# One group's hi-word finish moved from ScalarE to GpSimd in an 8-core one-hot pooling kernel

## The chip, the cores and the metric

The kernel runs on all 8 cores of one Trainium2 chip, each core with 128 of the 1024 batch rows and no traffic between cores. The metric is the device time of the slowest core, in microseconds; lower is better. The engines of a core are TensorE (PE, with its weight loads as PEld), VectorE (DVE), ScalarE (ACT), GpSimd (POOL) and SyncE (SP), which issues the loads.

## The reference

For each of 1024 users there are 200 history ids (0 means "no item") and 50 retrieved ids, over a table of 12,500 embeddings of 512 float32 numbers.

```
mask      = sequence_ids != 0
gathered  = item_embeddings[clip(sequence_ids - 1, 0)]
pooled    = sum(where(mask, gathered, 0)) / max(mask.sum(), 1)
user_rep  = pooled @ W_rec.T + b_rec
retrieved = item_embeddings[retrieved_indices].mean(axis=1)
gate      = sigmoid(concat(user_rep, retrieved) @ gate_W.T + gate_b)
fused     = gate * user_rep + (1 - gate) * retrieved
logits    = fused @ proj_W.T + proj_b            # 1024 x 12500
```

## The kernel before

There is no gather. Each core first counts, for each of its 128 rows, how often each item occurs (a histogram of 98 tiles of 128 items), and then multiplies the counts with the whole embedding table, which streams through SBUF once. The histogram is made by TensorE: an id is split into a low part (7 bits, one of 128) and a high part (one of 98), both are written as one-hot vectors in fp8, and for every row the product of the two one-hot matrices, over the row's ids, is its 128 x 98 count table. History ids weigh 1, retrieved ids 256, so that one table holds both counts, one in each byte.

A one-hot vector is made two fp8 values to a 16-bit word and in two steps. The compare (`compare_hi` L509, `compare_lo` L519) XORs a ramp with the id, on VectorE. The finish turns the result into the fp8 one or into zero by a multiply and an add: `lo_onehots` (L535, VectorE) for the low words, and for the high words `hi_onehots`, which exists twice, on ScalarE as a Relu (L343) and on VectorE as a multiply-add (L528). The finish works in place.

The 128 rows are cut into seven groups, numbered 0 to 6 in the code, of 24, 24, 24, 24, 16, 8 and 8 rows (`GROUP_ROWS`). The high words of a 24-row group are 128 x 2352, its low words 128 x 3072. Four buffers (`ONEHOTS`) are used in turn, so group 4 takes that of group 0. `ACT_GROUPS` says whose high words ScalarE finishes: 0, 1, 2, 3 and 5. VectorE finishes those of 4 and 6.

Each engine has its own instruction stream, and semaphores order them:

- VectorE does `compare_hi(0)`, and then for each group g `compare_lo(g)`, `hi_onehots(g)` where it is its own, `compare_hi(g + 1)` and `lo_onehots(g)`. After the groups come one `split_low` (L549) and the first `hist_weight` (L543), which waits until all tables have been taken.
- ScalarE does for each group g `hi_onehots(g)` where it is its own, and then takes the tables of group g - 1 out of PSUM (`take_table`, L326). A table has 8 rows, there are 16 of them and three PSUM slots.
- TensorE (`make_tables`, L662) waits for the group's low words and for its high words, and for a free PSUM slot; two small matmuls make each row's table. Before group 0 there are 31 filler matmuls (`keep_busy`, L705), behind groups 0, 1 and 2 four each, and three at the end. Then come the sums over the embedding table (L673), eight matmuls for each of 49 units.
- GpSimd writes the row numbers, ones and ramps at the start (L304 to L311) and then has nothing more to do. It issues no DMA.
- SyncE loads the units of the embedding table and of the projection weights, in order, each as soon as its buffer is free; nothing of the change lies in its stream.

After the embedding table come the small matmuls of user and gate and then the projection (L788, L789, L792) with its stores.

Of the kernel before, what the change touches and what calls it, by code (L numbers as in the profile page):

```python
# [6 lines left out]
ALU = mybir.AluOpType  # L7
# [30 lines left out]
GROUPS, G = len(GROUP_ROWS), max(GROUP_ROWS)  # L38
ONEHOTS = 4

ACT_GROUPS = (0, 1, 2, 3, 5)

TABLE_ROWS = 8
TABLE_SPANS = [(g, r, min(r + TABLE_ROWS, GROUP_FIRST[g] + GROUP_ROWS[g]))
# [49 lines left out]
def group_tables(g):  # L94

    return [i for i in range(TABLES) if TABLE_SPANS[i][0] == g]


def act_fixes(g):

    return sum(h <= g for h in ACT_GROUPS)


def block_cols(n):
# [28 lines left out]
def build(nc, ids, emb, w_rec, b_rec, w_gate, b_gate, w_proj, b_proj, out):  # L133
    bias_dram = nc.dram_tensor("bias_dram", (3, BIAS_P * BIAS_N), BF16, kind="Internal").ap()
    with ExitStack() as ctx:
        def sb(name, shape, dt, stack=ctx):
            return stack.enter_context(nc.sbuf_tensor(name, shape, dt))

        def sem(name):
            return ctx.enter_context(nc.semaphore(name))  # L140
# [16 lines left out]
        word_factor = sb("word_factor", [P, 1], F32)  # L157
        word_shift = sb("word_shift", [P, 1], F32)
# [5 lines left out]
        with ExitStack() as early:  # L164
            lo_word = sb("lo_word", [P, ONEHOTS, 2 * G, LO_WORDS], U16, early)
            hi_word = sb("hi_word", [P, ONEHOTS, 2 * G // SIDE, HI_WORDS, SIDE], U16, early)
# [50 lines left out]
        def cols_of(g):  # L217
            return slice(2 * GROUP_FIRST[g], 2 * (GROUP_FIRST[g] + GROUP_ROWS[g]))

        def sets_of(g):  # L220

            return 2 * GROUP_ROWS[g] // SIDE
# [16 lines left out]
        mask_ready = sem("mask_ready")  # L239
        lo_split = sem("lo_split")  # L240
        lo_spread = sem("lo_spread")
        hi_compared = sem("hi_compared")
        lo_compared = sem("lo_compared")
        late_hi_ready = sem("late_hi_ready")
# [32 lines left out]
        @block.sync  # L277
        def _(sp):
            def load_unit(u):
                before = raw_before(u)  # L280
                if before is not None:

                    sp.wait_ge(low_ready, before + 1)
                elif raw_slot(u) >= RAW:

                    sp.wait_ge(unit_used, 1)
                src = emb[u] if u < E_UNITS else w_proj[u - E_UNITS]
                sp.dma_start(raw_of(u)[:, 0:width(u)], src[:, 0:width(u)]).then_inc(raw_loaded[raw_slot(u)], 16)

            sp.dma_start(raw_ids[:, :], ids).then_inc(ids_loaded, 16)  # L290
            for step in load_order():
                if step == "gate":
                    sp.dma_start(wgate_sb[:, :, :], w_gate).then_inc(weights_loaded, 16)
                    sp.dma_start(wrec_sb[:, :, :], w_rec).then_inc(weights_loaded, 16)
                else:
                    load_unit(step)
                    if step == RAW - 1:
                        sp.dma_start(brec_sb[:, :], b_rec).then_inc(small_loaded, 16)
                        sp.dma_start(bgate_sb[:, :], b_gate).then_inc(small_loaded, 16)
                        sp.dma_start(bias_sb[0:BIAS_P, :], b_proj).then_inc(small_loaded, 16)  # L300

        @block.gpsimd
        def _(pool):
# [6 lines left out]
                .then_inc(ramps_ready, 1)  # L310
            nc.gpsimd.iota(column[:, :], pattern=[[1, P]], base=0, channel_multiplier=0).then_inc(ramps_ready, 1)  # L311

        @block.scalar
        def _(act):
            def spread_lo(cols):
# [5 lines left out]
            def take_table(i):  # L321

                _, first, stop = TABLE_SPANS[i]
                tiles = FIRST_TILES if i in LATE_TABLES else HI
                act.wait_ge(table_ready, i + 1)
                nc.scalar.activation(  # L326
                    counts[:, 0:tiles, first:stop],
                    table[:, i % TABLE_SLOTS, 0:stop - first, 0:tiles].rearrange("p b h -> p h b"),
                    ACT.Copy).then_inc(table_taken, 1)

            def take_rest(i):

                _, first, stop = TABLE_SPANS[i]
                nc.scalar.activation(
                    counts[:, FIRST_TILES:HI, first:stop],
                    table[:, i % TABLE_SLOTS, 0:stop - first, FIRST_TILES:HI].rearrange("p b h -> p h b"),
                    ACT.Copy).then_inc(rest_taken, 1)

            def hi_onehots(g):

                act.wait_ge(hi_compared, g + 1)
                words = hi_word[:, g % ONEHOTS, 0:sets_of(g)]
                nc.scalar.activation(words, words, ACT.Relu, scale=word_factor[:, :], bias=word_shift[:, :])\  # L343
                    .then_inc(hi_ready, 1)
# [57 lines left out]
            for g in range(GROUPS):  # L402
                if g in ACT_GROUPS:
                    hi_onehots(g)
                if g > 0:
                    for i in group_tables(g - 1):
                        take_table(i)
                if g == SPLIT_AT:
                    for u in range(EARLY_SPLITS):
                        split_high(u)  # L410
# [57 lines left out]
        def _(dve):  # L468
# [33 lines left out]
            def compare_hi(g):  # L502

                if g >= ONEHOTS:

                    dve.wait_ge(table_ready, group_tables(g - ONEHOTS)[-1] + 1)
                shape = [P, sets_of(g), HI_WORDS, SIDE]
                ids = hi_id[:, cols_of(g)].rearrange("p (s r) -> p s r", r=SIDE)
                nc.vector.tensor_tensor(hi_word[:, g % ONEHOTS, 0:sets_of(g)],  # L509
                                        hi_ramp[:, :, :].unsqueeze(1).broadcast_to(shape),  # L510
                                        ids.unsqueeze(2).broadcast_to(shape), ALU.bitwise_xor)\
                    .then_inc(hi_compared, 1)

            def compare_lo(g):

                dve.wait_ge(lo_spread, 1 if g == 0 else 2)
                cols = cols_of(g)
                shape = [P, cols.stop - cols.start, LO_WORDS // DUP, DUP]
                nc.vector.tensor_tensor(  # L519
                    lo_word[:, g % ONEHOTS, 0:cols.stop - cols.start, :].rearrange("p c (a b) -> p c a b", b=DUP),  # L520
                    lo_ramp[:, :].rearrange("p (a b) -> p a b", b=DUP).unsqueeze(1).broadcast_to(shape),
                    lo_runs[:, cols, :].unsqueeze(2).broadcast_to(shape), ALU.bitwise_xor).then_inc(lo_compared, 1)

            def hi_onehots(g):

                dve.wait_ge(hi_compared, g + 1)
                words = hi_word[:, g % ONEHOTS, 0:sets_of(g)]
                nc.vector.tensor_scalar(words, words, word_factor[:, :], word_shift[:, :], ALU.mult, ALU.add)\  # L528
                    .then_inc(late_hi_ready, 1)

            def lo_onehots(g):

                dve.wait_ge(lo_compared, g + 1)
                words = lo_word[:, g % ONEHOTS, 0:2 * GROUP_ROWS[g], :]
                nc.vector.tensor_scalar(words, words, float(-255 * FP8_ONE), float(FP8_ONE << 8), ALU.mult, ALU.add)\  # L535
                    .then_inc(lo_ready, 1)
# [36 lines left out]
            split_items()  # L573
            dve.wait_ge(ramps_ready, 4)
            compare_hi(0)
            for g in range(GROUPS):
                compare_lo(g)
                if g not in ACT_GROUPS:
                    hi_onehots(g)
                if g + 1 < GROUPS:  # L580
                    compare_hi(g + 1)
                lo_onehots(g)
            for u in range(EARLY_SPLITS):
# [62 lines left out]
        def _(pe):  # L646
            def make_tables(g):

                pe.wait_ge(lo_ready, g + 1)
                if g in ACT_GROUPS:  # L650
                    pe.wait_ge(hi_ready, act_fixes(g))
                else:
                    pe.wait_ge(late_hi_ready, g + 1 - act_fixes(g))
                for i in group_tables(g):
                    if i >= TABLE_SLOTS:

                        pe.wait_ge(table_taken, i - TABLE_SLOTS + 1)
                    for row in range(*TABLE_SPANS[i][1:]):
                        b, j = row - GROUP_FIRST[g], row - TABLE_SPANS[i][1]
                        for t in range(2):  # L660
                            half, r = 2 * (b // SIDE) + t, b % SIDE
                            last = nc.tensor.matmul(table[:, i % TABLE_SLOTS, j, 0:HI],  # L662
                                                    lo_bytes[0:TILE_IDS, g % ONEHOTS, half * SIDE + r, :],
                                                    hi_bytes[0:TILE_IDS, g % ONEHOTS, half, :, r, :],
                                                    start=t == 0, stop=t == 1)
                    last.then_inc(table_ready, 1)
# [175 lines left out]
```

## Time and profile before

| | |
|---|---|
| time, median of 3 runs | 205.22 us (204.85 to 205.32) |
| profiled execution, its own time | 204.86 us |
| its span, slowest core (core 4) | 203.1 us |
| spans of all cores | 202.2 to 203.1 us |
| granted TensorE clock, by core | 0.998 to 1.000 |
| PE / DVE / ACT / POOL busy | 195.6 / 161.5 / 157.4 / 1.4 us |

The span runs from the first to the last instruction; 204.86 - 203.1 = 1.76 us lie around it. All rows below are of core 4. A timeline row gives start, length, engine, line, operation, out<-in with partitions x elements, and in brackets the idle time ahead of it with what ended it. Records of one engine overlap a little at their ends, so what an instruction costs in its engine's stream is read from start to start.

### The profile page before, as it was taken

The numbers are of one execution on the slowest core, as the hardware profiler recorded it, in microseconds if no ns is written. First come the engines' busy times: TensorE is split into PE (matmuls) and PEld (weight loads), VectorE is DVE, ScalarE is ACT, GpSimd is POOL, SyncE is SP. The second block draws the span as 40 slices with busy tenths as digits, with TensorE's granted clock in tenths as the row PEclk, the third lists the DMA queues.
The fourth block names the chain that finished last, engine by engine and source line by source line (L and its number), as shares of the span: only waits on it lengthen the run. The fifth ranks groups of instructions, "written<-read, shape, count | busy, mean of one in ns | idle before, by whom it ended". The sixth has DMA issues, their size and how long they took to land.

```text
span 203.1 us, 3013 instructions; the slowest of 8 cores (202.2 to 203.1 us)
## 1 busy us (share of the span) xinstructions
PE 195.6 (96%) x1125; PEld 157.3 (77%) x1125; DVE 161.5 (80%) x211; ACT 157.4 (78%) x216; POOL 1.4 (1%) x9
## 2 busy tenths in 40 slices
PE   7878899999999999999999999999999999999994
PEld 3357778788888888888888899878878787878883
DVE  4999987997899778777787526687979799797970
ACT  2899989987777877778777447488989898898961
POOL 2000000000000000000000000000000000000000
PEclk9999999999999999999999999999999999999999
DMA  6999999999999999999999999999999999996223
GB/s 127 306 325 317 336 321 319 327 339 336 330 324 324 326 361 318 331 319 316 334 329 313 351 345 322 333 307 303 362 326 331 311 311 304 299 325 242 109 105 125
DMA packets 17207, 61.38 MB, mean 302 GB/s; under 512 B 2172, under 2 KB 2831, under 8 KB 16936
## 3 DMA queue, kind: packets, MB, share of 16 engines
q1 hardware_dynamic: 15006, 54.63, 83.9%
q10 hardware_dynamic: 2186, 6.55, 8.2%
q8 instruction: 9, 0.15, 0.3%
q14 instruction: 6, 0.05, 0.1%
HBM read 54.70 MB, written 6.48 MB: 301 GB/s over the span
## 4 chain that ended last, share of the span: by engine, by line
PE 86%; DVE 10%; DMA 1%; issue 0%; ACT 0%; DVEq 0%
PE psum L673 44%; PE psum L788 12%; PE psum L792 11%; PE psum L789 11%; DVE lo_word L519 4%; DVE hi_word L509 3%; DVE lo_word L535 2%; PE psum L765 2%; PE psum L771 2%; PE psum L754 2%; PE psum L662 2%; DMA raw_ids<-ids 1%; PE psum L700 1%; PE psum L705 0%; DVE hi_word L528 0%
## 5 line engine op out<-in xcount | busy, mean ns | idle before, releaser
L549 DVE TENSOR_TENSOR low<-raw,high 128x1024 fp32r<-128x1024 f32 x81 | 98.9, 1221 | 7.6 <-ACT high L357 6.6
L357 ACT ACTIVATE high<-raw 128x1024 fp32r<-128x1024 f32 x81 | 85.8, 1059 | 23.0 <-PE psum L673 17.4
L673 PE MATMUL psum<-high,weight 128*128 128x512 f32 x196 | 53.1, 391 | 0.1
L673 PE MATMUL psum<-low,weight 128*128 128x512 f32 x196 | 52.9, 390 | 0.0
L673 PEld LDWEIGHTS psum<-low,weight 128*128 128x128 f32 x196 | 36.8, 188 | 7.7
L673 PEld LDWEIGHTS psum<-high,weight 128*128 128x128 f32 x196 | 36.6, 188 | 7.9 <-ACT counts L326 0.6
L788 PE MATMUL psum<-high,weight 128*128 128x512 f32 (+1 forms) x100 | 39.2, 392 | 0.0
L792 PE MATMUL psum<-high,weight 128*128 128x512 f32 (+1 forms) x100 | 38.6, 386 | 0.0
L789 PE MATMUL psum<-low,weight 128*128 128x512 f32 (+1 forms) x100 | 38.5, 385 | 0.0
L543 DVE CAST weight<-counts 128x256 fp32r<-128x256 uint8 x49 | 14.2, 291 | 13.0 <-ACT high L357 12.6
L549 DVE TENSOR_TENSOR low<-raw_extra,high 128x1024 fp32r<-128x1024 f32 (+1 forms) x18 | 20.7, 1154 | 3.4 <-ACT high L357 3.0
L788 PEld LDWEIGHTS psum<-high,weight 128*128 128x128 f32 x100 | 18.8, 188 | 5.0 <-issue 1.4
L792 PEld LDWEIGHTS psum<-high,weight 128*128 128x128 f32 x100 | 18.8, 188 | 3.8
L789 PEld LDWEIGHTS psum<-low,weight 128*128 128x128 f32 x100 | 18.8, 188 | 3.6
L357 ACT ACTIVATE high<-raw_extra 128x1024 fp32r<-128x1024 f32 (+1 forms) x18 | 17.8, 1000 | 3.7 <-PE psum L792 3.2
L349 ACT ACTIVATE weight<-counts 128x256 fp32r<-128x256 uint8 x48 | 19.2, 401 | 0.0
L662 PEld LDWEIGHTS psum<-hi_word,lo_word 125*128 125x128 fp8e5 x256 | 12.0, 97 | 5.8 <-DVE lo_word L535 5.5
L662 PE MATMUL psum<-hi_word,lo_word 125*128 125x98 fp8e5 x256 | 13.0, 208 | 3.4 <-DVE lo_word L535 2.9
L386 ACT ACTIVATE stage<-psum 128x512 f32<-128x512 f32 (+1 forms) x25 | 14.3, 570 | 2.3 <-PE psum L792 2.3
L705 PE MATMUL psum<-ones 128*128 128x512 bf16 x46 | 12.2, 416 | 1.2 <-POOL ones L305 1.2
L326 ACT ACTIVATE counts<-psum 128x784 uint16<-128x784 f32 (+1 forms) x16 | 10.4, 744 | 0.9 <-PE psum L662 0.9
L343 ACT ACTIVATE hi_word<-hi_word,word_shift,word_factor 128x2352 uint16<-128x2352 uint16 (+1 forms) x5 | 10.5, 2105 | 0.4 <-DVE hi_word L509 0.4
(67 smaller groups left out, 81.3 us busy)
## 6 DMA issues: line engine op xcount, KB each, us to landing
raw<-emb SPq DMA_DIRECT2D x49, 512.0 KB, 13.2
raw<-w_proj SPq DMA_DIRECT2D x32, 512.0 KB, 19.2
raw_extra<-w_proj SPq DMA_DIRECT2D x16, 512.0 KB, 13.4
logits<-stage ACTq DMA_DIRECT2D x11, 512.0 KB, 8.8
wgate_sb<-w_gate SPq DMA_DIRECT2D x1, 2048.0 KB, 18.9
wrec_sb<-w_rec SPq DMA_DIRECT2D x1, 1024.0 KB, 21.2
logits<-stage ACTq DMA_DIRECT2D x2, 256.0 KB, 2.4
raw_extra<-w_proj SPq DMA_DIRECT2D x2, 212.0 KB, 22.6
```

The source lines that it names most:

```text
L343: nc.scalar.activation(words, words, ACT.Relu, scale=word_factor[:, :], bias=word_shift[:, :])\
L349: nc.scalar.activation(weight[:, u % PARTS, :, 1, :], count_bytes[:, 2 * u:2 * u + 2, 1, :], ACT.Copy).then_inc(retr_weight_ready, 1)
L357: nc.scalar.activation(high[:, u % PARTS, 0:width(u)], raw_of(u)[:, 0:width(u)], ACT.Copy).then_inc(high_ready, 1)
L386: nc.scalar.activation(stage[:, s, half * NCOL:half * NCOL + block_cols(n)], logits[n % 8][:, 0:block_cols(n)], ACT.Copy).then_inc(block_t ...
L543: nc.vector.tensor_copy(weight[:, u % PARTS, :, 0, :], count_bytes[:, 2 * u:2 * u + 2, 0, :])\
L549: nc.vector.tensor_tensor(low[:, u % PARTS, 0:width(u)], raw_of(u)[:, 0:width(u)], high[:, u % PARTS, 0:width(u)].bitcast(F32), ALU.subtract)\
L662: last = nc.tensor.matmul(table[:, i % TABLE_SLOTS, j, 0:HI], lo_bytes[0:TILE_IDS, g % ONEHOTS, half * SIDE + r, :], hi_bytes[0:TILE_IDS, ...
L673: last = nc.tensor.matmul(to, weight[:, u % PARTS, t, which, :], part[:, u % PARTS, t * HID:(t + 1) * HID], start=tile == 0 and part is hi ...
L705: nc.tensor.matmul(hist_sum.rearrange("p (a b) -> p a b", b=P), ones[:, :], ones[:, :].unsqueeze(1).broadcast_to([P, HID // P, P]), start= ...
L788: nc.tensor.matmul(to, mix_high[:, k, :], w_high, start=False, stop=False)
L789: nc.tensor.matmul(to, mix_high[:, k, :], w_low, start=False, stop=False)
L792: last = nc.tensor.matmul(to, mix_low[:, k, :], w_high, start=False, stop=k == KT - 1)
```

## The change

GpSimd gets one instruction: the finish of group 3's high words, as a multiply-add, after a new semaphore `early_hi_compared`. `compare_hi(3)` moves from group 2's place in VectorE's stream (between `compare_lo(2)` and `lo_onehots(2)`) to group 0's (between `compare_lo(0)` and `compare_hi(1)`). ScalarE finishes groups 0, 1, 2 and 4, VectorE groups 5 and 6: ScalarE gives up 3 and 5 and takes 4, VectorE gives up 4 and takes 5. TensorE waits for group 3 on `pool_hi_ready`. The counts that the waits use are adapted (`compares`, `dve_fixes`).

```diff
-ACT_GROUPS = (0, 1, 2, 3, 5)
+POOL_GROUP, COMPARED_IN = 3, 0
+ACT_GROUPS = (0, 1, 2, 4)
+def dve_fixes(g):
+    return sum(h not in ACT_GROUPS and h != POOL_GROUP for h in range(g + 1))
+def compares(g):
+    return sum(h != POOL_GROUP for h in range(g + 1))
...
+            pool.wait_ge(early_hi_compared, 1)
+            words = hi_word[:, POOL_GROUP % ONEHOTS, 0:sets_of(POOL_GROUP)]
+            nc.gpsimd.tensor_scalar(words, words, word_factor[:, :], word_shift[:, :], ALU.mult, ALU.add)\
+                .then_inc(pool_hi_ready, 1)
...
             def hi_onehots(g):      # on ScalarE and on VectorE
-                wait_ge(hi_compared, g + 1)
+                wait_ge(hi_compared, compares(g))
...
             def compare_hi(g):
-                    .then_inc(hi_compared, 1)
+                    .then_inc(early_hi_compared if g == POOL_GROUP else hi_compared, 1)
...
             for g in range(GROUPS):
                 compare_lo(g)
-                if g not in ACT_GROUPS:
+                if g == COMPARED_IN:
+                    compare_hi(POOL_GROUP)
+                if g not in ACT_GROUPS and g != POOL_GROUP:
                     hi_onehots(g)
-                if g + 1 < GROUPS:
+                if g + 1 < GROUPS and g + 1 != POOL_GROUP:
                     compare_hi(g + 1)
                 lo_onehots(g)
...
                 if g in ACT_GROUPS:
                     pe.wait_ge(hi_ready, act_fixes(g))
+                elif g == POOL_GROUP:
+                    pe.wait_ge(pool_hi_ready, 1)
                 else:
-                    pe.wait_ge(late_hi_ready, g + 1 - act_fixes(g))
+                    pe.wait_ge(late_hi_ready, dve_fixes(g))
```

## Rows read from the trace of the kernel before

**Rows 1.** The page: busy time of three engines, and the chain by engine.

```profile
PE 195.6 (96%) x1125; PEld 157.3 (77%) x1125; DVE 161.5 (80%) x211; ACT 157.4 (78%) x216; POOL 1.4 (1%) x9
PE 86%; DVE 10%; DMA 1%; issue 0%; ACT 0%; DVEq 0%
```

**Rows 2.** The chain that ended last, 5 to 31 us: start, length, what.

```profile
5.64 1.38 DVE hi_word L509
...
23.07 0.60 DVE hi_word L528
23.67 0.47 DVE hi_word L509
24.15 0.62 DVE lo_word L535
24.76 0.05 issue
24.81 1.65 PE psum L662 x32
...
27.55 0.91 PE psum L662 x16
28.47 0.65 PE psum L705 x3
29.12 0.11 issue
29.23 1.86 PE psum L673 x7
```

**Rows 3.** Timeline of DVE.

```profile
8.61 1.38 DVE L509 TENSOR_TENSOR hi_word<-hi_ramp,hi_id 128x2352 uint16<-128x2352 uint16 x1
9.90 0.96 DVE L535 TENSOR_SCALAR lo_word<-lo_word 128x3072 uint16<-128x3072 uint16 x1
10.77 1.75 DVE L519 TENSOR_TENSOR lo_word<-lo_ramp,lo_runs 128x3072 uint16<-128x3072 uint16 x1
...
26.68 0.49 DVE L528 TENSOR_SCALAR hi_word<-hi_word,word_factor,word_shift 128x784 uint16<-128x784 uint16 x1
27.07 0.43 DVE L535 TENSOR_SCALAR lo_word<-lo_word 128x1024 uint16<-128x1024 uint16 x1
27.40 1.23 DVE L549 TENSOR_TENSOR low<-raw,high 128x1024 fp32r<-128x1024 f32 x1
```

**Rows 4.** Timeline of ACT.

```profile
18.95 2.37 ACT L343 ACTIVATE hi_word<-hi_word,word_shift,word_factor 128x2352 uint16<-128x2352 uint16 x1
21.19 4.42 ACT L326 ACTIVATE counts<-psum 128x784 uint16<-128x784 f32 x6
25.41 1.12 ACT L343 ACTIVATE hi_word<-hi_word,word_shift,word_factor 128x784 uint16<-128x784 uint16 x1
26.35 1.04 ACT L326 ACTIVATE counts<-psum 128x784 uint16<-128x784 f32 x2
```

**Rows 5.** Timeline of PE.

```profile
10.91 2.40 PE L662 MATMUL psum<-hi_word,lo_word 125*128 125x98 fp8e5 x48 [1.45 <-DVE lo_word L535]
13.15 1.03 PE L705 MATMUL psum<-ones 128*128 128x512 bf16 x4
14.74 2.39 PE L662 MATMUL psum<-hi_word,lo_word 125*128 125x98 fp8e5 x48 [0.57 <-DVE lo_word L535]
```

**Rows 6.** Timeline of PEld over the first filler matmuls.

```profile
3.70 0.15 PEld L705 LDWEIGHTS psum<-ones 128*128 128x128 bf16 x1 [0.28 <-issue]
4.12 4.85 PEld L705 LDWEIGHTS psum<-ones 128*128 128x128 bf16 x23 [0.27 <-issue]
```

**Rows 7.** Timeline of POOL, its last three instructions.

```profile
1.06 0.69 POOL L307 IOTA hi_ramp<- 128x196 uint16 x1
1.70 0.18 POOL L309 IOTA lo_ramp<- 128x64 uint16 x1
1.83 0.23 POOL L311 IOTA column<- 128x128 uint16 x1
```

More of the change, by code:

```diff
@@ L241, in build @@
         lo_spread = sem("lo_spread")
+        early_hi_compared = sem("early_hi_compared")
+        pool_hi_ready = sem("pool_hi_ready")
         hi_compared = sem("hi_compared")
@@ L339, in hi_onehots @@
             def hi_onehots(g):
-                act.wait_ge(hi_compared, g + 1)
+                act.wait_ge(hi_compared, compares(g))
                 words = hi_word[:, g % ONEHOTS, 0:sets_of(g)]
@@ L524, in hi_onehots @@
             def hi_onehots(g):
-                dve.wait_ge(hi_compared, g + 1)
+                dve.wait_ge(hi_compared, compares(g))
                 words = hi_word[:, g % ONEHOTS, 0:sets_of(g)]
```

## The prediction

> **What bounds the kernel now.** I read the page first: TensorE is busy for 96% of the span and has 86% of the chain, VectorE 10% [rows 1]. Ten per cent of 203 us is 20 us, and the chain in order of time shows where they lie: from 5.64 us, when the high ids are there, to 24.76 us every piece of it is VectorE's, and the compares and finishes follow each other without a hole [rows 2]. From 24.81 to 28.47 us the chain names TensorE's last tables, but the last group starts at 27.55, right behind VectorE's last low-word finish (27.07 + 0.43 = 27.50) [rows 2, 3]. So the end of the table stage is set by VectorE's stream. Three filler matmuls and the first sums follow at 29.23, and from there TensorE bounds the kernel to its end; a microsecond gained or lost before 27.5 is one in the total, as the loads run far ahead.
>
> ScalarE is nearly as full: a high-word finish, then six tables, then the small finish of group 5, each starting where the one before ends [rows 4]. TensorE has air: 1.45 us idle before group 0, 0.57 before group 1 [rows 5]. GpSimd has ended at 2.06 us (1.83 + 0.23) [rows 7].
>
> **The change, part by part.**
>
> *VectorE's finishes.* It gives up the finish of group 4, 0.60 us of the chain [rows 2], and takes that of group 5, as large as that of group 6: 27.07 - 26.68 = 0.39 us from start to start [rows 3]. Net -0.21 us, all of it on the chain, as group 6's low words come 0.21 us earlier and nothing else holds the last group (below).
>
> *The moved compare.* `compare_hi(3)` costs 9.90 - 8.61 = 1.29 us [rows 3] behind `compare_lo(0)` and saves 1.29 behind `compare_lo(2)`. Low words of groups 0 and 1 come 1.29 us later, those from group 2 on at the old time. Zero for the chain's end. TensorE starts group 0 at 10.91 + 1.29 = 12.20 and group 1 at 14.74 + 1.29 = 16.03. A group of 48 matmuls takes 13.15 - 10.91 = 2.24 us from start to start, the four fillers 4 x 0.21 = 0.86 [rows 5, 6], so group 2 could start at 16.03 + 3.10 = 19.13 (its words are there by 18.5), group 3 at 22.2, and groups 4 to 6 need 1.5, 0.75 and 0.75 us: TensorE would be through group 5 at 26.7, before the last low words at 27.3. Its air pays for this.
>
> *ScalarE.* It gives up 21.19 - 18.95 = 2.24 us (group 3) and 26.35 - 25.41 = 0.94 (group 5) [rows 4] and takes group 4, with 1568 words halfway between 784 and 2352: (2.24 + 0.94) / 2 = 1.59. That is 1.59 less work. It starts group 1's finish 1.29 later, so it comes to the tables of group 4 some 0.3 us earlier than now (26.05 for 26.35). The table behind which group 6 needs a slot is taken at about 26.75, before 27.3. Its saving is thus worth nothing: VectorE's stream, not ScalarE's, releases the last group.
>
> *GpSimd's instruction.* The trace has no row in which GpSimd reads or computes. From below: its flat iotas take 0.18 us for 64 and 0.23 for 128 columns, 0.8 ns a column, so 2352 words take 1.8 us. From above: the ramp with the short inner rows takes 0.69 us for 196, 3.5 ns each, so 8.3 us [rows 7]. I take 2.35 us, the length of the same arithmetic on the same tile at ScalarE (2.37, [rows 4]). It can start when `compare_hi(3)` ends, near 10.0 us, and is needed when group 3's low words are ready, near 22 us. If nothing came in its way it would be hidden twelve microseconds deep, even at 8.3.
>
> *What it does to VectorE.* This is the term that decides, and no row shows it. One bound is zero. The other is the whole instruction, if VectorE stands still while GpSimd works on SBUF, since VectorE has no hole between 5.6 and 28.6 us in which this could hide. I take the whole, 2.35 us: VectorE finishes 3072 words in 10.77 - 9.90 = 0.87 us, 0.28 ns a word [rows 3], against ScalarE's 2.24 us for 2352, 0.95 ns a word [rows 4]. An engine more than three times as fast in the same arithmetic has more than one path into the memory, and a third party's path is likely to be one of these. That is an argument, not a measurement, and I give it its own chance.
>
> The Trainium skill, "SBUF — State Buffer", section "Who interferes with whom", says that VectorE and GpSimd share one pair of ports, held as an exclusive lock for a whole instruction, by VectorE in its two-port modes or with two SBUF inputs against a reading GpSimd, and that the loser blocks fully. No run here shows it yet; by that rule the sum is the one I forecast, without it that of the first rival. The Trainium skill, "GPSIMD Engine Reference", section 3.1, has about 1.8 cycles an element at 1.2 GHz for a tight loop: an estimate of 3.5 us for 2352 words, with which the sum would be 208.7.
>
> *TensorE behind it.* With VectorE held from about 11.3 us on, group 0 starts at 12.20 + 2.35 = 14.55, 5.1 us after the fillers end (10.91 - 1.45 = 9.46). Now 1.45 us of idle time leave its granted clock at full. At the start, after no matmuls, the fillers come 0.42 us apart until 4.12 us and 4.85 / 23 = 0.21 apart afterwards [rows 6]: twice as slow for 3.0 us, the 1.2 GHz level, so 1.5 us lost. If the same happens again, group 0 with its fillers ends at 14.55 + 3.10 + 1.5 = 19.15, groups 1 to 3 run back to back to 27.6, group 5 ends near 29.9, and group 6, which could start at 27.55 - 0.21 + 2.35 = 29.69, waits 0.2 us. I add 0.2 (between 0 and 0.7, with ScalarE's takes behind it).
>
> **Sum.** -0.21 + 2.35 + 0.2 = +2.34 us on the profiled execution's 204.86 is 207.2. That execution lay 0.36 below the median of the runs (205.22), on which it is 207.56. I predict 207.5.
>
> **Rivals.**
>
> *The two don't hinder each other.* GpSimd works beside VectorE, and what is left is -0.21 us: 205.0 against the median. For it: no row shows a stall, also not where GpSimd's iotas ran beside VectorE's first small instructions, but these only write and were tiny. If TensorE's clock falls in the 12.20 - 9.46 = 2.7 us gap, group 0 costs 1.5 more, the air takes it all but about 0.2, and the time is 205.2. A gain of more than 0.41 us would need another term, such as the 0.17 us that TensorE waits before group 5, which lie ahead of a later wait. The point from which this case decides is the stall: up to 0.2 us of it, the time is no worse than before.
>
> *GpSimd is starved.* VectorE's instructions follow each other without a hole, and if each has precedence, GpSimd runs only when VectorE rests at 28.63 - 0.21 = 28.4. Its 2.35 us end at 30.8, and groups 3 to 6 (5.2 us) end at 36.0 where they now end at 28.46: +7.5, 212.8. Against it: a waiting instruction needs only one of some twenty boundaries between VectorE's instructions.
>
> *GpSimd is slow and holds VectorE all the time.* At 8.3 us the sum is -0.21 + 8.3 + 0.2, 213.5. Against it: the high words lie flat, unlike the ramp.
>
> **How the numbers follow.** The forecast has 0.54, with its own range 206.8 to 209.5: a stall of 1.8 us (the lower bound) to 4 (well over half as much again as ScalarE's) and 0 to 0.5 for TensorE. No hindrance has 0.36; starved and slow 0.05 each. About 0.2% (0.41 us) is what a measurement of this kernel can tell from no change. The case without hindrance lies at 205.0 with 0.22 within that bound, and 0.14 for a gain beyond it, should a term that I hold for hidden be on the path. The slower cases sum to 0.64. The range 204.7 to 209.8 leaves out the two far cases and the better part of the gains, some 0.19.
>
> **What would show it.** Right: in the timeline of VectorE one instruction between 10 and 15 us that is 2 us longer than its kind, or starts 2 us late, beside GpSimd's new instruction; the last low-word finish near 29.2 instead of 27.07; TensorE idle for 5 us before group 0 and the first sum at 31.6 for 29.23. Wrong: VectorE's compares and finishes at their old 1.75, 1.38 and 0.96 us while GpSimd's record lies beside them, and the last finish at 26.86. GpSimd starved would be seen as TensorE's group 3 released by GpSimd after 28 us. ScalarE's steps are right if group 4's finish takes about 1.6 us from start to start and TensorE never waits for it.

## The result

| | kernel before | changed kernel |
|---|---|---|
| time, median | 205.27 us (204.85 to 205.48, 6 runs) | 207.57 us (207.09 to 208.03, 6 runs) |
| ratio | | 1.0120, 95% interval 1.0101 to 1.0139 |
| profiled execution, span of the slowest core | 203.1 us (core 4) | 205.9 us (core 1) |
| first high compare to first sum, on that core | 29.23 - 5.64 = 23.59 us | 32.23 - 5.75 = 26.48 us |

The change costs 2.30 us, or 1.2%; the forecast was 2.34 us by its sum and 207.5 us. In some runs of every kernel the cores of one die or of both have a lower granted clock and take some per cent longer, so times are compared with the kernel before on the same chip and, where such runs prevail, by the spans of the cores whose granted clock is 0.99 or more ("full-clock cores"). The last row of the table is the measure used below: from the start of VectorE's first high compare to the start of the first L673 sum (L696 in the changed kernel). It leaves out when the ids arrive, which moves by up to 1.3 us between cores and runs. Everything behind it lasts as long as before (205.9 - 32.23 = 173.7 us against 203.1 - 29.23 = 173.9).

Timeline of POOL and of DVE, changed kernel, core 1, to be held against [rows 3]:

```profile
10.20 5.74 POOL L329 TENSOR_SCALAR hi_word<-hi_word,word_factor,word_shift 128x2352 uint16<-128x2352 uint16 x1 [8.13 <-DVE hi_word L528]
...
8.72 2.67 DVE L528 TENSOR_TENSOR hi_word<-hi_ramp,hi_id 128x2352 uint16<-128x2352 uint16 x2
11.31 0.95 DVE L554 TENSOR_SCALAR lo_word<-lo_word 128x3072 uint16<-128x3072 uint16 x1
12.17 1.75 DVE L538 TENSOR_TENSOR lo_word<-lo_ramp,lo_runs 128x3072 uint16<-128x3072 uint16 x1
13.84 3.32 DVE L528 TENSOR_TENSOR hi_word<-hi_ramp,hi_id 128x2352 uint16<-128x2352 uint16 x1
17.09 0.95 DVE L554 TENSOR_SCALAR lo_word<-lo_word 128x3072 uint16<-128x3072 uint16 x1
17.96 1.74 DVE L538 TENSOR_TENSOR lo_word<-lo_ramp,lo_runs 128x3072 uint16<-128x3072 uint16 x1
19.73 0.96 DVE L554 TENSOR_SCALAR lo_word<-lo_word 128x3072 uint16<-128x3072 uint16 x1
...
26.85 0.48 DVE L547 TENSOR_SCALAR hi_word<-hi_word,word_factor,word_shift 128x784 uint16<-128x784 uint16 x1
27.24 0.56 DVE L528 TENSOR_TENSOR hi_word<-hi_ramp,hi_id 128x784 uint16<-128x784 uint16 x1
...
29.05 0.42 DVE L554 TENSOR_SCALAR lo_word<-lo_word 128x1024 uint16<-128x1024 uint16 x1
```

One compare, the one of group 2's high words, takes 3.32 us where its kind takes 1.38 [rows 3]: 1.94 us longer. It ends 1.2 us after GpSimd's record does (13.84 + 3.32 = 17.16 for 10.20 + 5.74 = 15.94), which is nearly the length of an unhindered compare. The VectorE instructions that lie beside the first 3.6 us of GpSimd's record keep their 0.95 and 1.75 us. The last finish starts at 29.05 - 5.75 = 23.30 us after the first compare, before it was 27.07 - 5.64 = 21.43: +1.87, the same on all eight cores to 0.02.

The rest of the way is TensorE's and ScalarE's. Timeline of PE, core 1:

```profile
12.31 2.39 PE L685 MATMUL psum<-hi_word,lo_word 125*128 125x98 fp8e5 x48 [2.59 <-DVE lo_word L554]
14.55 1.03 PE L728 MATMUL psum<-ones 128*128 128x512 bf16 x4
18.09 3.87 PE L685 MATMUL psum<-hi_word,lo_word 125*128 125x98 fp8e5 x48 [2.52 <-DVE lo_word L554]
```

and of the windows of the same core (bounds, length, five busy times with their instruction counts, granted clock, DMA share, GB/s):

```profile
12.00:16.00 4.00, 3.26 (x52) 2.53 (x52) 4.00 (x3) 3.91 (x4) 3.94 (x1) 1.00 1.01 315
16.00:20.00 4.00, 1.91 (x26) 1.91 (x27) 3.97 (x4) 2.80 (x2) 0.00 (x0) 0.79 0.91 293
20.00:24.00 4.00, 4.00 (x59) 3.52 (x57) 4.00 (x4) 2.36 (x4) 0.00 (x0) 0.79 0.98 338
```

TensorE idles 2.59 us before group 0, works for 3.26 us at full clock and idles 2.52 us before group 1. Then the mean granted clock of each of the next two windows is 0.79, so it is at its half level (1.2 GHz) for part of them, and group 1 takes 3.87 us for 2.39. The chain of waits of the changed kernel now leads over ScalarE:

```profile
13.92 3.24 DVE hi_word L528
...
18.09 3.87 PE psum L685 x48
...
23.61 2.30 ACT counts L345 x3
25.91 1.58 ACT hi_word L362
27.50 0.72 ACT counts L345
28.22 0.14 issue
28.35 3.12 PE psum L685 x64
```

The timeline of ACT has the same stretch:

```profile
25.81 1.69 ACT L362 ACTIVATE hi_word<-hi_word,word_shift,word_factor 128x1568 uint16<-128x1568 uint16 x1
27.40 3.10 ACT L345 ACTIVATE counts<-psum 128x784 uint16<-128x784 f32 x5
```

So it goes on five cores (0, 1, 4, 6 and 7), where the measure is 26.3 to 26.6 us. On cores 2 and 3 the second gap is as long, but the clock stays up and group 1 takes its old 2.39 us. On core 5 the clock falls too, but one group earlier, behind the first gap:

```profile
12.22 3.87 PE L685 MATMUL psum<-hi_word,lo_word 125*128 125x98 fp8e5 x48 [2.06 <-DVE lo_word L554]
15.94 1.03 PE L728 MATMUL psum<-ones 128*128 128x512 bf16 x4
18.00 2.39 PE L685 MATMUL psum<-hi_word,lo_word 125*128 125x98 fp8e5 x48 [1.04 <-DVE lo_word L554]
```

Group 0 ends 1.5 us late there, the gap behind it shrinks from 2.5 to 1.04 us, and group 1 starts as if nothing had happened. On all three cores the measure is 25.45 us (+1.86, the stall and little else). So the clock fell on six cores and cost something on five. In each of the six runs the slowest core is one whose granted clock is 0.992 or less, and cores at that level have spans 0.8 us longer than those at 0.997 or more (205.4 for 204.6 us in the mean). What decides whether the clock falls is not shown: core 6 loses it behind gaps of 0.91 and 2.51 us, core 3 keeps it behind 1.80 and 2.52.

### The profile page after: what moved, and what is told of

It is laid out like the page before. It is cut to its first block, busy times and chain, and to the rows that moved or that the text cites. A ratio compares the mean times of both kernels' runs of the same rounds, so it can differ in the third digit from the quotient of the medians.

```text
span 205.9 us, 3013 instructions; the slowest of 8 cores (204.7 to 205.9 us)
## 1 busy us (share of the span) xinstructions
PE 196.6 (95%) x1125; PEld 158.9 (77%) x1125; DVE 163.2 (79%) x211; ACT 156.7 (76%) x215; POOL 7.2 (3%) x10
## 4 chain that ended last, share of the span: by engine, by line
PE 88%; DVE 7%; ACT 2%; DMA 1%; issue 0%; DVEq 0%
PE psum L696 43%; PE psum L811 11%; PE psum L815 11%; PE psum L812 11%; PE psum L685 4%; DVE hi_word L528 4%; PE psum L794 2%; PE psum L788 2%; PE psum L777 2%; DVE lo_word L538 2%; ACT counts L345 1%; DMA raw_ids<-ids 1%; PE psum L723 1%; DVE lo_word L554 1%; ACT hi_word L362 1%; PE psum L728 1%
## 5 line engine op out<-in xcount | busy, mean ns | idle before, releaser
L696 PE MATMUL psum<-high,weight 128*128 128x512 f32 x196 | 53.1, 390 | 0.1
L696 PE MATMUL psum<-low,weight 128*128 128x512 f32 x196 | 52.9, 389 | 0.0
L696 PEld LDWEIGHTS psum<-high,weight 128*128 128x128 f32 x196 | 36.6, 188 | 8.0 <-ACT counts L345 0.6
L696 PEld LDWEIGHTS psum<-low,weight 128*128 128x128 f32 x196 | 36.8, 188 | 7.7
L685 PE MATMUL psum<-hi_word,lo_word 125*128 125x98 fp8e5 x256 | 14.2, 219 | 5.3 <-DVE lo_word L554 5.1
L685 PEld LDWEIGHTS psum<-hi_word,lo_word 125*128 125x128 fp8e5 x256 | 13.6, 104 | 6.9 <-DVE lo_word L554 6.4
L362 ACT ACTIVATE hi_word<-hi_word,word_shift,word_factor 128x2352 uint16<-128x2352 uint16 (+1 forms) x4 | 8.7, 2182 | 2.7 <-DVE hi_word L528 2.7
```

Of the source, the lines that this page charges most:

```text
L696: last = nc.tensor.matmul(to, weight[:, u % PARTS, t, which, :], part[:, u % PARTS, t * HID:(t + 1) * HID], start=tile == 0 and part is hi ...
```

## Experiments

"S" below is the distance from the start of the first high compare to the first sum: 23.59 us on all eight cores of the kernel before. The first four kernels are compared by the mean span of their full-clock cores; that of the kernel before on the same chip is 202.5 us (24 spans, 202.1 to 203.4).

**Theory A**: GpSimd's instruction keeps VectorE off SBUF for as long as it works, once, at 0.83 ns a word, and VectorE's stream sets the end. **Rivals**: the moved compare; the exchanged groups; the clock.

**e1_fillers.** The clock kept up.

```diff
-WARM_UP, BETWEEN, KEEP_BUSY = 31, {0: 4, 1: 4, 2: 4}, 3
+WARM_UP, BETWEEN, KEEP_BUSY = 43, {0: 15, 1: 4, 2: 4}, 3
```

> The changed kernel with 12 more filler matmuls before group 0 and 11 more behind it, so that TensorE idles for less than 1 us where it idled for 2.6 and 2.5 us. Theory A (VectorE stands still for 1.94 us behind GpSimd, and TensorE's clock, which fell in the changed kernel, makes up the rest): VectorE's long compare stays at 3.32 us, the clock stays at 1.00 in 16 to 24 us, and the time is 205.27 - 0.21 + 1.94 = 207.0 us, about 0.6 below the changed kernel's 207.57. Rival B (the clock costs nothing, TensorE's air takes it): 207.5. Rival C (the fallen clock is the main loss, the stall is hidden): 205.3.

204.7 us against 202.5 (14 spans), +2.2. The compare of 3.32 us is there; the clock is 1.00 from 12 to 28 us and group 1 takes 2.38 us on core 4. S is 25.45 us on five cores and 25.9 to 26.3 on three, whose longer row of fillers ended late and pushed group 0 to near 13 us. So the stage gets back the 1 us, and what stays is the stall. Whether the slowest core's time gets it back this run can't say; e11 comes back to it.

**e2_early_compare.** The kernel before with the compare alone moved (the counts that ScalarE waits for are adapted).

```diff
                 compare_lo(g)
+                if g == 0:
+                    compare_hi(3)
...
-                if g + 1 < GROUPS:
+                if g + 1 < GROUPS and g + 1 != 3:
                     compare_hi(g + 1)
```

> The kernel before with one thing changed: the compare of group 3's high words stands behind group 0's low compare, GpSimd does nothing and who finishes what is as before. Theory A: VectorE's end is unmoved, but ScalarE, which has no hole from 10.26 us on, starts group 1's finish 1.29 us late and has nothing to win it back; the slot for the last table comes near 28.4 instead of 27.55: about +0.9, 206.1 us, with no VectorE instruction longer than its kind. Rival (moving the compare is free for ScalarE too): 205.3. Rival (the moved compare and the idle TensorE behind it are the loss of the changed kernel): 207.3.

203.4 us against 202.5 (18 spans), +0.9; S = 24.50 us on all cores, +0.91. ScalarE's finish of group 5 ends late. From the timeline of ACT on core 7:

```profile
21.51 4.42 ACT L326 ACTIVATE counts<-psum 128x784 uint16<-128x784 f32 x6
25.73 1.13 ACT L343 ACTIVATE hi_word<-hi_word,word_shift,word_factor 128x784 uint16<-128x784 uint16 x1
```

and of PE there:

```profile
26.96 1.66 PE L664 MATMUL psum<-hi_word,lo_word 125*128 125x98 fp8e5 x32 [0.59 <-DVE lo_word L535]
```

The 32 matmuls are groups 5 and 6. The row names VectorE's low words, whose last finish happened to end at the same moment; but group 5 needed only the low words of group 5, done at 25.5 us, and its high words, done at 25.73 + 1.13 = 26.86. A row of the trace names the last arrival of all, not the one that the instruction waited for. (The expectation had the 0.9 us from another wait of the same engine, for the slot of the last table; groups 5 and 6 run as one row here, without that wait.) So the moved compare costs 0.9 us unless ScalarE is relieved; in the changed kernel it is, by 1.59 us, and this cost is absent there. Both halves of the change belong together.

**e3_vector_finishes.** The changed kernel, with group 3's finish on VectorE and none on GpSimd.

```diff
-            pool.wait_ge(early_hi_compared, 1)
-            words = hi_word[:, POOL_GROUP % ONEHOTS, 0:sets_of(POOL_GROUP)]
-            nc.gpsimd.tensor_scalar(words, words, word_factor[:, :], word_shift[:, :], ALU.mult, ALU.add)\
-                .then_inc(pool_hi_ready, 1)
...
+                if g == POOL_GROUP - 1:
+                    dve.wait_ge(early_hi_compared, 1)
+                    words = hi_word[:, POOL_GROUP % ONEHOTS, 0:sets_of(POOL_GROUP)]
+                    nc.vector.tensor_scalar(words, words, word_factor[:, :], word_shift[:, :], ALU.mult, ALU.add)\
+                        .then_inc(pool_hi_ready, 1)
```

> The changed kernel with the finish of group 3's high words on VectorE, ahead of group 2's low-word finish, and nothing on GpSimd. Theory A (the stall is GpSimd's work and nothing else): the 1.94 us go and an instruction of 2352 / 3072 x 0.87 = 0.67 us comes: 205.27 - 0.21 + 0.67 = 205.7 us. Rival (the loss comes from the moved compare, the exchanged groups or the clock): 207 us or more.

203.2 us against 202.5 (28 spans), +0.7 (expected +0.4). S = 24.19 us on all cores, +0.60. No compare is longer than 1.38 us, group 1 takes its 2.39 us on all cores, and VectorE's added finish takes 17.64 - 16.84 = 0.80 us from start to start (core 6), where 0.67 was expected:

```profile
16.84 0.88 DVE L602 TENSOR_SCALAR hi_word<-hi_word,word_factor,word_shift 128x2352 uint16<-128x2352 uint16 x1
17.64 0.95 DVE L550 TENSOR_SCALAR lo_word<-lo_word 128x3072 uint16<-128x3072 uint16 x1
```

The same work costs VectorE 0.80 us if it does it itself and 1.94 us if GpSimd does it for it. Order and groups are those of the changed kernel, and -0.21 + 0.80 = 0.59 us accounts for the 0.60 of S, so the rivals "moved compare" and "exchanged groups" fall.

**e4_scratch_full.** GpSimd's instruction alone, in the kernel before, on words that nobody uses (the memory of group 3's low words, long before group 3; VectorE's low compare of group 3 waits for it to be done).

```diff
+            nc.gpsimd.memset(scratch[:, 0:2352], 0).then_inc(scratch_set, 1)
+            pool.wait_ge(scratch_set, 1)
+            pool.wait_ge(hi_compared, 2)
+            nc.gpsimd.tensor_scalar(scratch[:, 0:2352], scratch[:, 0:2352], word_factor[:, :], word_shift[:, :], ALU.mult, ALU.add).then_inc(scratch_done, 1)
...
+                if g == 3:
+                    dve.wait_ge(scratch_done, 1)
```

> The kernel before, with a GpSimd multiply-add added over 2352 words of a low-word buffer that is not yet in use (set to a constant earlier by GpSimd); it starts when the second high compare ends, near 10 us, as in the changed kernel, and its result is overwritten. Nobody needs its end before 18 us. Theory A (one holds the other off SBUF for the whole instruction): one VectorE instruction between 10 and 17 us is longer by 1.9 to 2.0 us, all others keep their length, and the time is 205.27 + 1.94 = 207.2 us or up to 1 us more. Rival B (VectorE was slow for another reason): all VectorE instructions at their old length, 205.3 us. Rival C (the two share, GpSimd's record of 5.74 us is its work at its own pace): several VectorE instructions a little longer each.

205.1 us against 202.5 (16 spans), +2.6. On core 4:

```profile
10.30 5.65 POOL L318 TENSOR_SCALAR lo_word<-lo_word,word_factor,word_shift 128x2352 uint16<-128x2352 uint16 x1 [6.22 <-DVE hi_word L516]
...
10.03 0.95 DVE L544 TENSOR_SCALAR lo_word<-lo_word 128x3072 uint16<-128x3072 uint16 x1
10.90 1.75 DVE L528 TENSOR_TENSOR lo_word<-lo_ramp,lo_runs 128x3072 uint16<-128x3072 uint16 x1
12.57 1.37 DVE L516 TENSOR_TENSOR hi_word<-hi_ramp,hi_id 128x2352 uint16<-128x2352 uint16 x1
13.86 2.90 DVE L544 TENSOR_SCALAR lo_word<-lo_word 128x3072 uint16<-128x3072 uint16 x1
```

This time a finish stands still, 2.90 for 0.95 us: again 1.95 us, in another kind of instruction. S is 25.53 or 25.54 us on five of the cores, +1.94: the stall goes into the end of the stage whole. Most of the remaining 0.7 us lies ahead of S: the constant that GpSimd writes first delays the first id instruction (e7 shows that row), and the first compare starts at 5.77 us on all cores, in the traced run of the kernel before at 4.84 to 5.64. On four cores the clock fell at group 1 (3.2 to 3.9 us for 2.39) behind a gap of 2.52 us, and S is at most 0.23 us longer for it (25.76 on core 1): with the compare not moved, more idle time stands behind that group.

**e5_fillers_again.** The kernel of e1_fillers on another chip.

> The changed kernel with the 12 and 11 more fillers once more, to have the slowest core's time where no die is disturbed. VectorE's stall of 1.94 us stays, TensorE's clock stays at full: 207.0 us against 205.27 before and 207.57 for the changed kernel. If the clock's fall is worth nothing to the slowest core: 207.5.

207.07 and 207.14 us against 204.64, 204.75 and 205.12 of the kernel before there, +2.35 (runs with full-clock cores alone). The absolute time is the expected one, but this chip's kernel before is 0.5 faster than the first chip's, and the difference is no smaller than the changed kernel's 2.30. Hence the comparison side by side at the end.

**e6_scratch_half.** As e4_scratch_full, with 1176 words in both of GpSimd's instructions.

> The added GpSimd multiply-add over 1176 words instead of 2352. Theory A (GpSimd waits for its turn, then works at 1.2 words a ns while VectorE stands still): one VectorE instruction longer by 1.94 / 2 = 0.97 us, the same one as with 2352 words; GpSimd's record 5.65 - 0.97 = 4.7 us, of which 3.7 are waiting. Rival (the 5.65 us are work at its own pace, 2.4 ns a word): record 2.9 us, ending near 13.1 us, and no VectorE instruction longer.

205.45 us, one run. Core 0:

```profile
10.06 4.67 POOL L318 TENSOR_SCALAR lo_word<-lo_word,word_factor,word_shift 128x1176 uint16<-128x1176 uint16 x1 [6.96 <-DVE hi_word L516]
...
12.32 1.38 DVE L516 TENSOR_TENSOR hi_word<-hi_ramp,hi_id 128x2352 uint16<-128x2352 uint16 x1
13.61 1.93 DVE L544 TENSOR_SCALAR lo_word<-lo_word 128x3072 uint16<-128x3072 uint16 x1
```

The same instruction stands still, 0.98 us; S = 24.56 on all cores, +0.97. Half the words, half the stall: (1.95 - 0.98) / 1176 = 0.82 ns a word and nothing fixed. The record shrinks by the same 0.98, from 5.65 to 4.67; the 3.7 us in it that don't shrink go by without a VectorE instruction being held.

**e7_scratch_memset.** As e4_scratch_full, but the late instruction only writes.

```diff
-            nc.gpsimd.tensor_scalar(scratch[:, 0:2352], scratch[:, 0:2352], word_factor[:, :], word_shift[:, :], ALU.mult, ALU.add).then_inc(scratch_done, 1)
+            nc.gpsimd.memset(scratch[:, 0:2352], 1).then_inc(scratch_done, 1)
```

> In place of the multiply-add GpSimd writes a constant to the same 2352 words and reads nothing. If only a reading GpSimd stands in VectorE's way, all VectorE instructions from 10 us on keep their length. If any GpSimd instruction does, one of them is longer by about 2.0 us, the length of the first such write (2.06 us from 2.03 us on).

205.03 us, one run, S = 23.59 on all cores: nothing. Core 0:

```profile
2.01 2.06 POOL L315 MEMSET lo_word<- 128x2352 uint16 x1
10.23 2.74 POOL L318 MEMSET lo_word<- 128x2352 uint16 x1 [6.16 <-DVE hi_word L516]
...
3.00 1.21 DVE L488 TENSOR_SCALAR from_end<-raw_ids,wrap 128x256 f32<-128x256 int32 x1 [1.16 <-DMA raw_ids<-ids]
10.02 0.95 DVE L544 TENSOR_SCALAR lo_word<-lo_word 128x3072 uint16<-128x3072 uint16 x1
10.89 1.75 DVE L528 TENSOR_TENSOR lo_word<-lo_ramp,lo_runs 128x3072 uint16<-128x3072 uint16 x1
```

The late write takes 2.74 for 2.06 us, 0.68 more, as if it waited for the finish at 10.02 to end near 10.9 and then ran beside the compares, none of which is longer. The early write had begun when VectorE's first id instruction came: that one takes 1.21 us where it takes 0.35 otherwise (in e6 too, where the first write is over at 3.1 us and the instruction starts at 3.62). So a write does stand in the way of VectorE's TENSOR_SCALAR, and not of its two-input compares. The Trainium skill, "SBUF — State Buffer", section "Who interferes with whom", has it so: two-input instructions contend only with a GpSimd instruction that reads SBUF, those in a two-port mode with either. The trace agrees for the compares (1.75 us unchanged) and fits for the TENSOR_SCALAR (1.21 for 0.35 us), though no row says in which mode it ran.

**e8_scratch_late.** As e4_scratch_full, started behind group 3's tables.

```diff
-            pool.wait_ge(hi_compared, 2)
+            pool.wait_ge(hi_compared, 6)
+            pool.wait_ge(table_ready, 12)
```

The waits for the end of the scratch work are moved as well, to places that hold nothing up here: VectorE's to the weights of unit 6, and one to SyncE's loads into the spare buffers.

> The same multiply-add over 2352 words, but started near 24.5 us, when group 3's tables are made and VectorE's instructions are short (0.33 to 0.6 us each). In the changed kernel and in the first of these runs three VectorE instructions went by and the fourth stood still, 3.6 us after GpSimd's start. If it is a count, the fourth instruction (a low-word finish near 25.7 us) is longer by 1.94 us. If it is a time, the stall comes 3.6 us after the start, near 28.1 us, at a subtract of the embedding stage.

208.26 us, one run. Core 0:

```profile
24.93 5.85 POOL L320 TENSOR_SCALAR lo_word<-lo_word,word_factor,word_shift 128x2352 uint16<-128x2352 uint16 x1 [20.85 <-PE psum L674]
...
27.21 0.42 DVE L546 TENSOR_SCALAR lo_word<-lo_word 128x1024 uint16<-128x1024 uint16 x1
27.55 1.22 DVE L560 TENSOR_TENSOR low<-raw,high 128x1024 fp32r<-128x1024 f32 x1
28.92 2.00 DVE L554 CAST weight<-counts 128x256 fp32r<-128x256 uint8 x1 [0.16 <-ACT counts L335]
```

From 24.93 us on, the instruction in flight and six more go by at their old length, and the stall (2.00 for 0.29, 1.71 us) hits the eighth, behind VectorE's first hole. The count is refuted. If it is a time, it is more than 2.6 us (the subtract at 27.55 still passes) and no more than the 3.6 us after which all early runs hold an instruction; "the first hole" explains this run as well, but not the early ones, which have none. S is 25.30, +1.71. Five of the cores have spans of 206.2 to 206.5 us and the others 204.6 to 204.9: on those five the clock falls at the start of the sums (a granted mean of 0.67 from 32 to 36 us on core 3, 1.00 on core 0), behind TensorE's idle 1.8 us. A stall that costs 1.7 us can thus cost 3.3.

**e9_scratch_twice.** Two multiply-adds: 588 words while VectorE waits for the ids, and the 2352 words of e4_scratch_full.

> GpSimd does two multiply-adds: one over 588 words near 2.6 us, while VectorE waits for the ids, and the 2352-word one near 10 us as in the first of these runs. Rival S (the first 3.6 us of GpSimd's record are its own start-up, paid once): the early record takes some 4 us, and the late one only 2 to 3 us, with the stall in the VectorE instruction that starts near 10.9 us. Rival W (they are waiting for VectorE to let it in): the early record takes 588 / 1.2 = 0.5 us plus a little, and the late one 5.65 us again with the stall at 13.9 us. In both the stall is 1.94 us.

213.03 us, one run, against 210.98 of the kernel before on that chip, +2.05; S is 25.5 to 25.8 us. Core 0:

```profile
2.70 0.68 POOL L317 TENSOR_SCALAR lo_word<-lo_word 128x588 uint16<-128x588 uint16 x1
...
9.98 5.67 POOL L323 TENSOR_SCALAR lo_word<-lo_word,word_factor,word_shift 128x2352 uint16<-128x2352 uint16 x1 [1.44 <-DVE hi_word L521]
...
13.55 2.90 DVE L549 TENSOR_SCALAR lo_word<-lo_word 128x3072 uint16<-128x3072 uint16 x1
```

With VectorE at rest, 588 words take 0.68 us; later 2352 words take 5.67, and VectorE's finish again 2.90. It is waiting (rival W), not a start-up paid once. One thing is left open: the early instruction takes its factor and its shift as constants, the late one reads them from tensors.

**e10_changed_again, e11_fillers_beside, e12_vector_beside.** The changed kernel, the one with fillers and the one with VectorE's finish, on one chip, whose kernel before takes 210.98 us (no core of any kernel has a granted clock above 0.97 there).

> The changed kernel itself, beside the next one on the same chip. 1.0120 times the kernel before, as measured at first; cores whose granted clock stays above 0.997 about 1 us shorter than those at 0.99.

> The changed kernel with 12 and 11 more fillers, beside the changed kernel on the same chip. If the fall of TensorE's clock costs the slowest core anything: 0.3 to 0.9 us less than the changed kernel, that is 206.6 to 207.3 where the changed kernel has 207.57. If it costs nothing: equal.

> The changed kernel with group 3's finish on VectorE and none on GpSimd, on the same chip. From its trace: the stream from the first high compare to the last low-word finish took 22.04 us against 21.43 before, so 205.27 + 0.61 = 205.9; 1.7 us less than the changed kernel.

| | time | ratio to before, 95% interval |
|---|---|---|
| changed kernel | 213.45 us | 1.0123, 1.0096 to 1.0150 |
| with fillers | 213.44 us | 1.0116, 1.0081 to 1.0150 |
| with VectorE's finish | 211.58 us | 1.0034, 1.0020 to 1.0049 |

The finish on GpSimd thus costs 213.45 - 211.58 = 1.87 us more than the same finish on VectorE, of which VectorE's stream has 23.30 - 22.04 = 1.26; the rest of the change, with VectorE's 0.80 us in it, costs 0.6 us, where 0.61 was expected. e10's second expectation can't be read on this chip; in the first six runs the difference was 0.8 us. The fillers gain nothing that is measured, though S falls from 26.4 to 26.6 us on six cores to 25.45 on seven. In the profiled run with fillers the slowest cores are two whose ids came late (first compare at 6.12 and 6.13 us, the changed kernel's at 5.68 at the latest), and four runs each don't average this out: their interval of 0.7% is wider than the 1 us in question. How much the fall of the clock costs the slowest core is open: nothing by the fillers, some 0.6 us by 1.87 - 1.26.

No kernel here beats the kernel before; of those with the change, the nearest, with VectorE's finish, is 0.3% slower.

## Why the prediction was right, and where its steps were not

One more row of the kernel before, DVE on core 4, for the third point:

```profile
12.44 1.38 DVE L509 TENSOR_TENSOR hi_word<-hi_ramp,hi_id 128x2352 uint16<-128x2352 uint16 x1
```

- **VectorE's stream sets the end, and GpSimd's time is added to it.** Right, and shown: by e4_scratch_full with nothing else changed (S +1.94), by e6_scratch_half in proportion, by e3_vector_finishes without it.
- **VectorE's finishes, -0.21 us.** Right: group 5's finish takes 0.39 us from start to start in the changed kernel too (27.24 - 26.85).
- **The moved compare, zero.** Not quite. `lo_onehots(2)` now comes directly behind the compare that it waits for, 19.73 - 17.96 = 1.77 us from start to start. In the kernel before, where another instruction stands between, it is 12.44 - 10.77 = 1.67 ([rows 3] and the row above): 0.10 us more. e2_early_compare has it in the same place, and its stream is 21.56 us for 21.43.
- **ScalarE.** Group 4's finish takes 27.40 - 25.81 = 1.59 us, as worked out. That its saving is worth nothing was put too simply: e2_early_compare shows that without the relief the moved compare costs 0.9 us. And "TensorE never waits for it" failed on the five cores whose clock fell at group 1, where its takes and this finish are on the chain.
- **GpSimd's length, 2.35 us.** This term was mis-sized: 1.95 us. ScalarE's row was the wrong neighbour; the lower bound, the slope of the flat iotas (0.8 ns a column, [rows 7]), was right to 0.05 ns, by luck in part, as it is the difference of two short records, 0.18 and 0.23. The estimate by the Trainium skill, "GPSIMD Engine Reference", section 3.1 (3.5 us by 1.8 cycles an element) does not hold here either. That figure is for longer loop bodies; for a short one (its k of at most 2) the same section has 1.03 cycles an element, an estimate of 2352 x 1.03 / 1.2 = 2.0 us, and with that the measured 1.95 agrees.
- **The place of the stall.** Wrong. The forecast had VectorE held from about 11.3 us, at the first boundary between instructions. It is held from 13.9 us; GpSimd waits 3.6 us, past three VectorE instructions. The starved rival had half of the matter: VectorE does go first, but for a few microseconds only.
- **TensorE, +0.2 us.** Its mechanism came, but mostly elsewhere and larger. With the later stall there are two gaps, of 0.9 to 2.6 and of 2.5 us, instead of one of 5.1. On core 5 the clock falls at group 0, as the forecast had it, and the idle time behind takes all of it. On five cores it falls at group 1, where no idle time is left behind, and costs 0.8 to 1.1 us of S. On two it stays up. The first sum, expected at 31.6 us, came at 32.23 on core 1.

The terms on core 1: -0.21 + 1.96 + 0.10 (VectorE, sum 1.85; the stream measures 1.87) + 1.02 behind it = +2.89 us of S; on core 3 +1.86. The forecast's total was nearer than its parts: 0.4 too much in the stall and too little elsewhere nearly cancelled, which is luck. The first rival (no hindrance) falls, GpSimd's starving and its slow work too.

## What to carry to other kernels

A multiply-add given to GpSimd is not free because GpSimd is idle. Where VectorE's stream is full and sets the end, GpSimd's whole working time was added to that stream (here 0.83 ns a word), and against VectorE it would pay only if VectorE needed longer itself: here it needed 0.80 us for 1.94. While VectorE was at rest (588 words, e9, core 0), and for a late write that reads nothing (e7), VectorE's stream lost nothing. Look for the stall in VectorE's records and not in GpSimd's, and not at once behind its start. And judge a new stall also by the gaps that it makes on TensorE, and by what stands behind them: its clock fell on six cores of eight and cost 0.8 to 1.1 us of the stage on the five where no idle time was left behind the slow group.

## What the runs showed of the hardware that was not expected

- GpSimd's record holds its waiting: 5.74, 5.65 and 5.67 us for 2352 words, 4.67 for 1176, during which VectorE stands still for 1.94 to 1.95 and for 0.98; with VectorE at rest 588 words take 0.68.
- A waiting GpSimd multiply-add lets back-to-back VectorE instructions pass. The one that is held starts 3.6 us after GpSimd's record or, in the late run, 4.0 us after it (28.92 - 24.93) and behind VectorE's first hole; three have passed in the one case, seven in the other. What ends the waiting is not settled. The Trainium skill's "SBUF — State Buffer", section "Who interferes with whom", says that whoever issues first gets the shared pair of ports for the whole instruction while the other blocks. Such a lock is seen here, a VectorE instruction standing still for GpSimd's whole work; that GpSimd gets its turn when the VectorE instruction in flight ends is not, and the measurement decides.
- A GpSimd write of 2352 words beside two-input compares costs these nothing (1.75 us as before); ahead of a VectorE TENSOR_SCALAR it holds that one up (1.21 for 0.35 us).
- TensorE's granted clock fell behind a gap of 1.8 us on five of eight cores (e8), and in the changed kernel behind 2.06 us on core 5; on other cores gaps of 2.5 us left it at full.
